# Gathers of the third edge group into places of their own, and the sums cleared by ACT, in a two-layer graph network

## The chip, the cores and the metric

One core of a Trainium2 chip. The metric is the device time of one execution in microseconds (us), here of a kernel that holds the whole program. Engines: PE is TensorE, DVE is VectorE, ACT is ScalarE, POOL is GpSimd, SP is SyncE, which issues most of the plain DMAs. POOL issues the indirect DMAs, the gathers.

## The reference

1250 nodes with 512 features each, 21250 edges sorted by their destination `dst`.

```python
h = relu(layernorm(x)); x = x + L0(h)          # relational sum, 32 edge types, 8 bases
h = relu(layernorm(x)); x = x + L1(h)          # message passing, below
# L1
edge_feat = concat([h[src], h[dst], edge_attr])            # 512 + 512 + 64
hid       = mish(edge_feat @ W1 + b1)
messages  = mish(hid @ W2 + b2)
agg       = segment_sum(messages, dst)
u         = mish(concat([h, agg]) @ W3 + b3)
out       = layernorm(h + u @ W4 + b4) * gamma + beta
```

with `mish(z) = z * tanh(softplus(z))`.

## The kernel before, in words

The program runs in stages: the first layer, `node_products` (which multiplies the nodes by the two node parts of W1 and stores the products `xa_rows` and `xb_parts` in device memory), `edge_mlp`, and `node_mlp`. The change lies in `edge_mlp` alone, and there in its first 50 us.

`edge_mlp` takes the edges in tiles of 128 and in groups of TG = 4 tiles; there are 42 groups, numbered from 0 in the code, so the *first* group is number 0 and the *third* is number 2. Each engine has a program of its own, written out by hand as steps; semaphores carry the order between them. A program has two forms, chosen by the data when it runs: a general one, and the plain one (`general` is 0) that runs here. Step j of every engine works on several groups at once: PE does the second product of group j, the first product of group j + 3 and the sums of group j - 2. The steps before step 3 are written out; from there a hardware loop runs.

For one group:

1. POOL gathers four tiles of rows of `xa_rows` (256 KB each) into X, in the slot `d % 2` of the group (`rows_of_edges`, the DMA at line 1540). It waits until the gathers of the group two before have landed (`a_in`), and until DVE has multiplied the group two before (`hid`), since that reads the same slot of X. Then it makes the "left sides" of the next group from the edge attributes (`left_sides`, lines 1568 to 1571), which need that group's attributes to have landed.
2. SP fetches the attributes and destinations (`attributes`, lines 1627 and 1629, into `ea` and `dst_b`) and one window of `xb_parts` for each tile (`windows`, line 1637, into `wx`); a window waits for PE to have read the one before in its place.
3. DVE compares destinations for the windows (`window_rows`, line 1362, four small scalar operations into `ea_n`).
4. PE makes the first product of a tile in PSUM, two matmuls (`edge_products`, lines 1125 and 1129); two banks take turns, so tile k waits for DVE's addition of tile k - 2.
5. DVE adds the gathered rows and the product into X (`preactivation`, line 1376); tile 0 waits for all four gathers.
6. ACT computes mish's factor in three passes over a group: sigmoid (line 1265), arctan (line 1276), sine (line 1281), each of 2048 elements per partition. DVE multiplies by X into U (`times`, line 1381), which releases `hid`.
7. PE transposes a tile of U (line 1139), ACT and DVE split it into a high part (line 1290) and a low part (line 1388), PE multiplies by W2 (12 matmuls, line 1151), DVE adds b2 (line 1398), and the second mish goes the same way through X2 and U2 (sigmoid at line 1271).
8. PE sums each tile over a window of nodes (line 1158), and DVE adds the window into `aggt` (line 1410), which must have been cleared (`agg_zero`).

POOL's order at the head is: gathers of group 0, left sides of groups 0 and 1, then for each d from 1 the gathers of group d and the left sides of group d + 1; behind group 2 it clears `aggt`, 5064 elements on each of 128 partitions (`clear_sums`, line 1579). DVE's order in step 0, which is the one that the third group passes through, is: low part of tile 1 of group 0; additions of tiles 0 and 1 of group 2; window rows of group 3; additions of tiles 2 and 3 of group 2; low part and second addition of group 0; the multiplication of group 1.

U2 has two slots of 2048 elements per partition, one for each parity of the group; the second is first written by the second sigmoid of group 1, which ACT does in step 2. XB (1024 elements) is used in the general form alone. Part of U2 and all of X2 share their place with the inputs of earlier matmuls, which run until 593 us.

Of the kernel before, what the change touches and what calls it, by code (L numbers as in the profile page):

```python
# [21 lines left out]
ALU = mybir.AluOpType  # L22
ACT = mybir.ActivationFunctionType
AX_X = mybir.AxisListType.X

P = 128
N = 1250
E = 21250
D = 512
KC = D // P  # L30
# [14 lines left out]
NPAD = N + WN  # L45
# [37 lines left out]
def wait(eng, sem, value):  # L83

    if not (isinstance(value, int) and value <= 0):
        eng.wait_ge(sem, value)
# [905 lines left out]
def edge_mlp(nc, st, sbuf, psum, sem, aggt, edge_weights, first_half, xa_rows, xb_parts, edge_attr,  # L992
# [17 lines left out]
    U2 = sbuf(st, "U2", [P, 2, GF])  # L1010
    XB = sbuf(st, "XB", [P, 2, D])
# [5 lines left out]
    X = sbuf(st, "X", [P, 2, GF])  # L1017
# [12 lines left out]
    pz1 = psum(st, "pz1", [P, 2, D])  # L1030
# [14 lines left out]
    z1_at = sem(st, "z1_at")  # L1045
# [3 lines left out]
    hid = sem(st, "hid")  # L1049
    sig2 = sem(st, "sig2")  # L1050
    quarter = sbuf(st, "quarter", [P, 1])
    quarter_at = sem(st, "quarter_at")
    arc2 = sem(st, "arc2")
    sin2 = sem(st, "sin2")
# [12 lines left out]
    agg_zero = sem(st, "agg_zero")  # L1067
# [11 lines left out]
    def tiles_in(i, d):  # L1079

        whole = isinstance(i, int) and i == 0 and d == GROUPS - 1
        return REAL - (GROUPS - 1) * TG if whole else TG
# [4 lines left out]
    def grp(i, d):  # L1087
        return 2 * i + d

    def tile(i, d, k):  # L1090
        return 2 * TG * i + TG * d + k

    def count(i, d, per=16):

        return per * i + per * (d // 2 + 1)

    def steps(eng, step, first, last):

        lo, hi = 3, GROUPS - 5
        hi -= (hi - lo + 1) % 2  # L1100
        for j in range(first, lo):
            step(0, j, j)
        with eng.Fori(0, (hi - lo + 1) // 2, 1) as i:
            for p in range(2):
                step(i, lo + p, None)
        for j in range(hi + 1, last + 1):
            step(0, j, j)

    def there(j, d):

        return j is None or 0 <= j + d < GROUPS
# [138 lines left out]
            eng.wait_ge(wx_in[TG - 1], 16 * GROUPS)  # L1250

    def act_program(eng, general):
        eng.wait_ge(quarter_at, 1)

        def tiles(i, d):
            return TG if general else tiles_in(i, d)

        def columns(i, d):
            return slice(0, tiles(i, d) * D)

        def sigmoid_1(i, d):
            cols = columns(i, d)
            eng.wait_ge(z1_at, tile(i, d, tiles(i, d)))
            wait(eng, t_mm, tile(i, d - 1, 0))
            eng.activation(U1[:, d % 2, cols], X[:, d % 2, cols], ACT.Sigmoid, scale=-1.0).then_inc(sig1, 1)

        def sigmoid_2(i, d):
            cols = columns(i, d)
            eng.wait_ge(z2_at, tile(i, d, tiles(i, d)))
            wait(eng, sum_mm, tile(i, d - 1, 0))  # L1270
            eng.activation(U2[:, d % 2, cols], X2[:, d % 2, cols], ACT.Sigmoid, scale=-1.0).then_inc(sig2, 1)

        def arc(u, i, d, sig, done):
            cols = columns(i, d)
            eng.wait_ge(sig, grp(i, d) + 1)
            eng.activation(u[:, d % 2, cols], u[:, d % 2, cols], ACT.Arctan).then_inc(done, 1)  # L1276

        def sine(u, i, d, arc, done):
            cols = columns(i, d)
            eng.wait_ge(arc, grp(i, d) + 1)  # L1280
            eng.activation(u[:, d % 2, cols], u[:, d % 2, cols], ACT.Sin, bias=quarter[:, :], scale=-2.0)\  # L1281
                .then_inc(done, 1)

        def hi_part(i, d, k):
            if k >= tiles(i, d):
                return
            t = tile(i, d, k)
            eng.wait_ge(t_mm, t + 1)
            wait(eng, z2_mm, t - 1)
            eng.activation(h_hi[:, k % 2, :], pt[:, k % 2, :], ACT.Identity).then_inc(hi_at, 1)  # L1290

        def last_messages():

            n = REAL - (GROUPS - 1) * TG
            s = (GROUPS - 1) % 2
            own = [slice(k * D, (k + 1) * D) for k in range(n)]
            eng.wait_ge(sum_mm, (GROUPS - 2) * TG)
            for k in range(n):
                eng.wait_ge(z2_at, (GROUPS - 1) * TG + k + 1)
                eng.activation(U2[:, s, own[k]], X2[:, s, own[k]], ACT.Sigmoid, scale=-1.0)\  # L1300
                    .then_inc(sig2, 1)
            for k in range(n):
                eng.wait_ge(sig2, GROUPS + k)
                eng.activation(U2[:, s, own[k]], U2[:, s, own[k]], ACT.Arctan).then_inc(arc2, 1)
            for k in range(n):
                eng.wait_ge(arc2, GROUPS + k)
                eng.activation(U2[:, s, own[k]], U2[:, s, own[k]], ACT.Sin, bias=quarter[:, :],
                               scale=-2.0).then_inc(sin2, 1)

        def plain_step(i, d, j):  # L1310
            if there(j, 0):
                sigmoid_1(i, d)
                arc(U1, i, d, sig1, arc1)
                sine(U1, i, d, arc1, sin1)
                for k in range(TG):
                    hi_part(i, d, k)
                sigmoid_2(i, d)
                arc(U2, i, d, sig2, arc2)
                sine(U2, i, d, arc2, sin2)

        def step(i, d, j):
            if there(j, -2) and j != GROUPS + 1:
                arc(U2, i, d - 2, sig2, arc2)
            if there(j, 0):
                hi_part(i, d, 1)
            if there(j, -2) and j != GROUPS + 1:
                sine(U2, i, d - 2, arc2, sin2)
            if there(j, 1):
                arc(U1, i, d + 1, sig1, arc1)
            if there(j, 0):  # L1330
                hi_part(i, d, 2)
            if there(j, 1):
                sine(U1, i, d + 1, arc1, sin1)
            if j == GROUPS:
                last_messages()
            elif there(j, -1):
                sigmoid_2(i, d - 1)
            if there(j, 0):
                hi_part(i, d, 3)
            if there(j, 2):  # L1340
                sigmoid_1(i, d + 2)
            if there(j, 1):
                hi_part(i, d + 1, 0)

        steps(eng, plain_step if general else step, -2, GROUPS + 1)

    def dve_program(eng, general):
        starts = [eng.alloc_register(f"l1_start{general}{k}") for k in range(TG)]
        eng.memset(quarter[:, :], HALF_PI).then_inc(quarter_at, 1)

        def tiles(i, d):
            return TG if general else tiles_in(i, d)
# [14 lines left out]
        def preactivation(i, d, k):  # L1367
            if k >= tiles(i, d):
                return
            if k == 0 and general:  # L1370
                eng.wait_ge(x_at, grp(i, d) + 1)
            if k == 0 and not general:
                eng.wait_ge(a_in[d % 2], count(i, d, 64) - 16 * (TG - tiles(i, d)))
            eng.wait_ge(z1_mm, tile(i, d, k) + 1)
            own = X[:, d % 2, k * D:(k + 1) * D]
            eng.tensor_tensor(own, own, pz1[:, k % 2, :], ALU.add).then_inc(z1_at, 1)

        def times(u, z, i, d, sine, done):
            eng.wait_ge(sine, grp(i, d) + 1)
# [150 lines left out]
    def pool_program(eng, general):  # L1530
        xb_rows = xb_parts.rearrange("n h f -> n (h f)")

        def rows_of_edges(i, d):
            s = d % 2
            if d >= 2:
                eng.wait_ge(a_in[s], count(i, d - 2, 64))
            wait(eng, hid, grp(i, d) - 1)
            for k in range(TG if general else tiles_in(i, d)):
                t = tile(i, d, k)
                eng.indirect_dma_start(X[:, s, k * D:(k + 1) * D], None, xa_rows,  # L1540
                                       bass.IndirectOffsetOnAxis(ap=src_idx[:, t:t + 1], axis=0))\
                    .then_inc(a_in[s], 16)
            if general:
                add_rows_of_nodes(i, d)
# [29 lines left out]
        def step(i, d):  # L1574
            rows_of_edges(i, d)
            left_sides(i, d + 1)

        def clear_sums():
            eng.memset(aggt[:, :, :].rearrange("p c n -> p (c n)"), 0.0).then_inc(agg_zero, 1)

        if general:
            eng.wait_ge(z3_at, Z3_LATE)
            clear_sums()
        rows_of_edges(0, 0)
        left_sides(0, 0)
        left_sides(0, 1)
        for d in range(1, GROUPS - 1):
            step(0, d)
            if d == 2 and not general:
                clear_sums()  # L1590
        rows_of_edges(0, GROUPS - 1)

        def split(raw, hi, lo, done):
# [22 lines left out]
    with nc.Block() as block:  # L1616
# [37 lines left out]
        @block.gpsimd  # L1654
        def _(eng):
            branch(eng, pool_program)
# [5 lines left out]
        @block.scalar  # L1662
        def _(eng):
            branch(eng, act_program)

        @block.vector
        def _(eng):
            branch(eng, dve_program)
# [291 lines left out]
```

## Time and profile before

| | |
|---|---|
| runs | 1484.21, 1481.87, 1476.69 us; median 1481.87 |
| the profiled execution | 1477.05 us, its span 1474.8 us |
| mean granted clock of TensorE | 0.981 |
| PE busy | 1357.0 us, 92% of the span, 7382 matmuls |
| PE weight loads busy | 1136.2 us, 77% |
| DVE busy | 1005.3 us, 68% |
| ACT busy | 862.7 us, 58% |
| POOL busy | 517.0 us, 35% |
| the edge stage | from about 574 us; its loop's even part from about 650 to 1300 us |

Times in the rows below are microseconds from the start of the span unless marked ns. "Busy" is the time in which an engine executes; a row's bracket says how long its engine had been idle before it and what ended that. L1381 is line 1381 of the kernel. The granted clock is the share of TensorE's full clock that it was given. The busy share of the whole span is an average over stages with different limits; what a wait costs is read in its stage.

### The profile page before, as it was taken

Reading aid. Unit: us, or ns where it says so; the run is one execution under the profiler, and the core shown is the slowest. Engines: PE = TensorE matmul, PEld = TensorE weight load, DVE = VectorE, ACT = ScalarE, POOL = GpSimd, SP = SyncE. Lnnn points to the kernel's source line nnn. Section 1 sums busy time; section 2 is a strip of 40 time slices with the busy share of each in tenths; the row PEclk is TensorE's granted clock in tenths of the full one; section 3 lists DMA queues with packets and bytes.
Section 4 is the critical chain, followed back from the end, with each engine's and each line's share of the span. In section 5 each row is a group of like instructions: output and inputs, shape, how many; then the busy total and the mean of one; then the engine's idle time right before and its main releaser. Section 6 shows DMA issues by size and latency. Waiting matters only on the chain. (4 is left out here: it accounts for less than half of the span.)

```text
span 1474.8 us, 23431 instructions
## 1 busy us (share of the span) xinstructions
PE 1357.0 (92%) x7382; PEld 1136.2 (77%) x7382; DVE 1005.3 (68%) x1843; ACT 862.7 (58%) x759; POOL 517.0 (35%) x536
## 2 busy tenths in 40 slices
PE   4888888999999699799999999999999999999894
PEld 2777777777777477578888888888888888888673
DVE  7777777453444765577777777777777777776347
ACT  8200000333333221688888888888888888888562
POOL 2677776130000245533333333333333333324110
PEclk9999999999999799899999999999999999999997
DMA  6677776222222565433333333333323333330402
GB/s 149 180 206 207 206 221 190 72 79 78 73 73 78 179 210 148 118 90 90 89 89 89 91 89 91 89 92 91 92 84 91 93 89 89 89 106 10 107 1 69
DMA packets 69407, 161.34 MB, mean 109 GB/s; under 512 B 13232, under 2 KB 13784, under 8 KB 69356
## 3 DMA queue, kind: packets, MB, share of 16 engines
q0 software_dynamic: 26800, 87.84, 20.9%
q1 hardware_dynamic: 42076, 72.70, 17.4%
q8 instruction: 25, 0.41, 0.1%
q10 hardware_dynamic: 480, 0.18, 0.1%
q14 instruction: 26, 0.21, 0.0%
HBM read 144.21 MB, written 16.45 MB: 109 GB/s over the span
## 5 line engine op out<-in xcount | busy, mean ns | idle before, releaser
L1540 POOL DMA_INDIRECT X<-xa_rows,src_idx x167 | 160.8, 963 | 470.5 <-DVE U L1381 422.6
L1151 PE MATMUL pz<-w_hi,h_hi 128*128 128x512 f32 x668 | 271.5, 406 | 0.0
L1151 PE MATMUL pz<-w_hi,h_lo 128*128 128x512 f32 x668 | 262.3, 393 | 0.0
L1151 PE MATMUL pz<-w_lo,h_hi 128*128 128x512 f32 x668 | 261.5, 391 | 0.0
L455 ACT ACTIVATE wb_hi<-coef 128x512 fp32r<-128x512 f32 x64 | 40.5, 632 | 353.0 <-PEq L512 209.4
L336 PE MATMUL l_ps<-S,rows 128*128 128x128 f32 x1344 | 186.3, 286 | 30.3 <-DMA rows<-h_rows,src_idx 11.1
L336 PEld LDWEIGHTS l_ps<-S,rows 128*128 128x128 f32 x1344 | 163.9, 194 | 52.7 <-issue 39.9
L1381 DVE TENSOR_TENSOR U<-U,X 128x2048 f32<-128x2048 f32 (+1 forms) x83 | 189.0, 2277 | 5.0 <-ACT U L1281 4.8
L330 POOL DMA_INDIRECT rows<-h_rows,src_idx x168 | 162.4, 967 | 58.3 <-PE l_ps L336 30.7
L1158 PEld LDWEIGHTS pg<-one,U 128*128 128x128 f32 x1336 | 166.6, 191 | 10.5 <-issue 0.3
L1388 DVE TENSOR_TENSOR h_lo<-pt,h_hi 128x512 fp32r<-128x512 f32 x167 | 115.1, 689 | 78.5 <-ACT h_hi L1290 58.6
L1281 ACT ACTIVATE U<-U,quarter 128x2048 f32<-128x2048 f32 (+1 forms) x83 | 166.0, 2000 | 0.5
L1398 DVE TENSOR_TENSOR X<-pz,b2b 128x512 f32<-128x512 f32 x167 | 114.2, 685 | 73.4 <-PE pz L1151 73.0
L1290 ACT ACTIVATE h_hi<-pt 128x512 fp32r<-128x512 f32 x167 | 98.1, 587 | 101.7 <-PE pz L1151 54.7
L1276 ACT ACTIVATE U<-U 128x2048 f32<-128x2048 f32 (+1 forms) x83 | 157.5, 1898 | 0.1
L1158 PE MATMUL pg<-one,U 128*128 128x16 f32 x1336 | 157.1, 255 | 0.0
L350 DVE TENSOR_TENSOR G<-G,l_ps 128x512 f32 x168 | 115.5, 687 | 57.4 <-PE l_ps L336 50.9
L1151 PEld LDWEIGHTS pz<-w_hi,h_lo 128*128 128x128 f32 x668 | 125.8, 188 | 29.6
L1151 PEld LDWEIGHTS pz<-w_lo,h_hi 128*128 128x128 f32 x668 | 126.5, 189 | 25.0
L1151 PEld LDWEIGHTS pz<-w_hi,h_hi 128*128 128x128 f32 x668 | 126.3, 189 | 25.0 <-DVE h_lo L1388 0.4
L523 PE MATMUL l_ps<-wb_hi,g_hi 128*125 128x512 f32 x320 | 127.9, 400 | 4.4 <-DVE g_lo L708 3.5
L705 DVE TENSOR_TENSOR wb_lo<-coef,wb_hi 128x512 fp32r<-128x512 f32 x64 | 45.7, 715 | 121.9 <-ACT wb_hi L455 121.9
(191 smaller groups left out, 2332.3 us busy)
## 6 DMA issues: line engine op xcount, KB each, us to landing
coef<-in_bases SPq DMA_DIRECT2D x64, 256.0 KB, 2.7
ea<-in_edge_attr SPq DMA_DIRECT2D x84, 128.0 KB, 2.7
wx<-xb_parts SPq DMA_DIRECT2D x168, 64.0 KB, 1.8
xb_parts<-parts_b SPq DMA_DIRECT2D x10, 448.0 KB
w1ab<-in_w SPq DMA_DIRECT2D x4, 1024.0 KB, 6.7
h_rows<-h SPq DMA_DIRECT2D x8, 448.0 KB
rows<-h_rows,src_idx POOLq DMA_INDIRECT x168, 3.7
dst_b<-in_dst_e SPq DMA_DIRECT2D x42, 64.0 KB, 2.4
```

Source lines behind the costliest of these rows:

```text
L330: eng.indirect_dma_start(rows[:, q, :], None, h0_rows, bass.IndirectOffsetOnAxis(ap=src_idx[:, t:t + 1], axis=0))\
L336: mm = eng.matmul(ps[:, bank, c * NB * WN:(c + 1) * NB * WN], rows[:, q, c * P:(c + 1) * P], S[:, q, :, :].rearrange("p b n -> p (b n)"), ...
L350: return eng.tensor_tensor(window, window, ps[:, bank, :].rearrange("p (m n) -> p m n", n=WN), ALU.add)
L523: mm = eng.matmul(b_ps[0:NP, k, :], a[:, s, cols], w[:, s, :], start=(m == 0 and n == 0), stop=(m == pieces - 1 and n == 2))
L1151: mm = eng.matmul(pz2[:, k % 2, :], part[:, k % 2, c * P:(c + 1) * P], w[:, c, :], start=(n == 0), stop=(n == 3 * KC - 1))
L1158: mm = eng.matmul(pg[:, k % 2, c * WN:(c + 1) * WN], U2[:, s, k * D + c * P:k * D + (c + 1) * P], one[:, s, k, :], start=True, stop=True)
L1276: eng.activation(u[:, d % 2, cols], u[:, d % 2, cols], ACT.Arctan).then_inc(done, 1)
L1281: eng.activation(u[:, d % 2, cols], u[:, d % 2, cols], ACT.Sin, bias=quarter[:, :], scale=-2.0)\
L1381: eng.tensor_tensor(u[:, d % 2, cols], u[:, d % 2, cols], z[:, d % 2, cols], ALU.mult)\
L1388: eng.tensor_tensor(h_lo[:, k % 2, :], pt[:, k % 2, :], h_hi[:, k % 2, :].bitcast(F32), ALU.subtract).then_inc(lo_at, 1)
L1398: eng.tensor_tensor(X2[:, d % 2, k * D:(k + 1) * D], pz2[:, k % 2, :], b2b[:, :], ALU.add)\
L1540: eng.indirect_dma_start(X[:, s, k * D:(k + 1) * D], None, xa_rows, bass.IndirectOffsetOnAxis(ap=src_idx[:, t:t + 1], axis=0))\
```

## The change

`rows_of_edges` has a special case for the third group in the plain form. Its four gathers go to `third_home(k)`: tiles 0 and 1 to the upper half of the second slot of U2, tiles 2 and 3 to XB. They no longer wait for `hid`. DVE's addition reads them there and writes X as before; it waits for `hid` of the first group itself. ACT's second sigmoid of the second group waits until those additions are done. The clearing of `aggt` leaves POOL's program; ACT does it as the first instruction of its program, as a copy of a column of zeros (`none`) spread over 5064 elements, behind a second small memset of DVE.

```diff
+    none = sbuf(st, "none", [P, 1])
...
+    def third_group(i, d):
+        return isinstance(i, int) and i == 0 and d == 2
+
+    def third_home(k):
+        return U2[:, 1, (2 + k) * D:(3 + k) * D] if k < 2 else XB[:, k - 2, :]
...
     def act_program(eng, general):
-        eng.wait_ge(quarter_at, 1)
+        eng.wait_ge(quarter_at, 2)
+        eng.activation(aggt[:, :, :].rearrange("p c n -> p (c n)"), none[:, :].to_broadcast([P, KC * NPAD]),
+                       ACT.Copy).then_inc(agg_zero, 1)
...
             wait(eng, sum_mm, tile(i, d - 1, 0))
+            if isinstance(i, int) and i == 0 and d == 1 and not general:
+                eng.wait_ge(z1_at, tile(0, 3, 0))
             eng.activation(U2[:, d % 2, cols], X2[:, d % 2, cols], ACT.Sigmoid, scale=-1.0).then_inc(sig2, 1)
...
         eng.memset(quarter[:, :], HALF_PI).then_inc(quarter_at, 1)
+        eng.memset(none[:, :], 0.0).then_inc(quarter_at, 1)
...
-            own = X[:, d % 2, k * D:(k + 1) * D]
-            eng.tensor_tensor(own, own, pz1[:, k % 2, :], ALU.add).then_inc(z1_at, 1)
+            own = rows = X[:, d % 2, k * D:(k + 1) * D]
+            if third_group(i, d) and not general:
+                rows = third_home(k)
+                eng.wait_ge(hid, 1)
+            eng.tensor_tensor(own, rows, pz1[:, k % 2, :], ALU.add).then_inc(z1_at, 1)
...
-            wait(eng, hid, grp(i, d) - 1)
+            apart = third_group(i, d) and not general
+            if not apart:
+                wait(eng, hid, grp(i, d) - 1)
             for k in range(TG if general else tiles_in(i, d)):
                 t = tile(i, d, k)
-                eng.indirect_dma_start(X[:, s, k * D:(k + 1) * D], None, xa_rows,
+                home = third_home(k) if apart else X[:, s, k * D:(k + 1) * D]
+                eng.indirect_dma_start(home, None, xa_rows,
...
-        def clear_sums():
-            eng.memset(aggt[:, :, :].rearrange("p c n -> p (c n)"), 0.0).then_inc(agg_zero, 1)
-
         if general:
             eng.wait_ge(z3_at, Z3_LATE)
-            clear_sums()
...
             step(0, d)
-            if d == 2 and not general:
-                clear_sums()
```

## Rows read from the trace of the kernel before

**Rows 1.** Stages: each engine's busy us (instructions), granted clock, DMA share, GB/s.

```profile
600.00:610.00 10.00, 6.02 (x23) 4.63 (x22) 3.16 (x4) 4.21 (x4) 6.78 (x8) 0.75 0.49 144
...
700.00:900.00 200.00, 200.00 (x1145) 171.96 (x1144) 155.86 (x287) 175.22 (x133) 69.31 (x77) 1.00 0.32 90
```

**Rows 2.** Waits from 596 to 660: us in total, times, the longest.

```profile
POOL X L1540 <- DVE U L1381: 31.3, 4, 11.3
...
DVE X L1376 <- DMA X<-xa_rows,src_idx: 9.6, 4, 4.8
```

**Rows 3.** Timeline of POOL at the head: start, us, operation, count, idle before.

```profile
585.41 0.99 POOL L1540 DMA_INDIRECT X<-xa_rows,src_idx  x1 [0.16 <-issue]
...
594.75 0.61 POOL L1568 CAST ea_hl<-ea 128x512 fp32r<-128x512 f32 x1 [4.58 <-DMA dst_b<-in_dst_e]
...
596.00 1.28 POOL L1571 TENSOR_TENSOR ea_hl<-ea,ea_n 64x512 fp32r<-64x512 f32 x1
602.22 0.98 POOL L1540 DMA_INDIRECT X<-xa_rows,src_idx  x1 [4.94 <-DVE U L1381]
...
609.44 4.32 POOL L1579 MEMSET aggt<- 128x5064 f32 x1
619.76 0.99 POOL L1540 DMA_INDIRECT X<-xa_rows,src_idx  x1 [6.00 <-DVE U L1381]
```

**Rows 4.** Timeline of DVE at the head.

```profile
574.92 0.06 DVE L1349 MEMSET quarter<- 128x1 f32 x1 [1.12 <-PEq L778]
...
585.85 0.87 DVE L1362 TENSOR_SCALAR ea_n<-dst_b,win_node 32x128 fp32r<-32x128 int32 x4
...
595.42 1.28 DVE L1376 TENSOR_TENSOR X<-X,pz 128x512 f32<-128x512 f32 x2 [1.59 <-DMA X<-xa_rows,src_idx]
...
599.18 2.28 DVE L1381 TENSOR_TENSOR U<-U,X 128x2048 f32<-128x2048 f32 x1
...
604.16 0.69 DVE L1388 TENSOR_TENSOR h_lo<-pt,h_hi 128x512 fp32r<-128x512 f32 x1 [0.16 <-ACT h_hi L1290]
609.69 1.28 DVE L1376 TENSOR_TENSOR X<-X,pz 128x512 f32<-128x512 f32 x2 [4.85 <-DMA X<-xa_rows,src_idx]
611.01 3.28 DVE L1362 TENSOR_SCALAR ea_n<-dst_b,win_node 32x128 fp32r<-32x128 int32 x4
614.32 1.29 DVE L1376 TENSOR_TENSOR X<-X,pz 128x512 f32<-128x512 f32 x2
...
616.72 2.28 DVE L1381 TENSOR_TENSOR U<-U,X 128x2048 f32<-128x2048 f32 x1
```

**Rows 5.** Timeline of PE at the head.

```profile
607.15 0.39 PE L1151 MATMUL pz<-w_hi,h_lo 128*128 128x512 f32 x1
610.43 0.50 PE L1125 MATMUL pz<-wc_hi,ea_hl 128*128 128x512 f32 x1 [2.90 <-DVE X L1376]
...
613.21 0.63 PE L1151 MATMUL pz<-w_lo,h_hi 128*128 128x512 f32 x1
...
627.93 0.50 PE L1125 MATMUL pz<-wc_hi,ea_hl 128*128 128x512 f32 x1 [0.99 <-DVE X L1376]
```

**Rows 6.** Timeline of ACT at the head.

```profile
588.11 1.28 ACT L1265 ACT_TABLE_LOAD   x1 [18.64 <-DVE X L1376]
...
611.65 0.60 ACT L1290 ACTIVATE h_hi<-pt 128x512 fp32r<-128x512 f32 x1 [5.72 <-PE pt L1139]
...
613.56 2.00 ACT L1281 ACTIVATE U<-U,quarter 128x2048 f32<-128x2048 f32 x1
```

**Rows 7.** Timeline of SP's DMA queue: the attributes of groups three and four.

```profile
587.92 1.17 SPq L1627 DMA_DIRECT2D ea<-in_edge_attr  x2
...
598.35 1.12 SPq L1627 DMA_DIRECT2D ea<-in_edge_attr  x2
```

**Rows 8.** Line 1362 from 610.9 to 611.2: duration ns min/median/max, first and last start.

```profile
L1362 DVE TENSOR_SCALAR ea_n<-dst_b,win_node x1: 2824/2824/2824, 611.0 to 611.0; 32x128 fp32r<-32x128 int32 x1
```

**Rows 9.** Groups of ACT: clearing of G in the first layer, busy us and mean ns.

```profile
L418 ACT ACTIVATE G<-zero 128x5120 f32<-128x5120 f32 x1 | 4.5, 4473 | 0.0
```

## The prediction

> **What bounds the kernel now.** I read the stages first [rows 1]: in the loop of the edge stage TensorE is busy for all 200 of 200 us at a granted clock of 1.00, so a change there must shorten TensorE's own work, and this one doesn't. At the head of the stage, from 600 to 610 us, TensorE is busy 6.02 us of 10, at a granted clock of 0.75. So the head, some 50 us of the span of 1474.8, is the only place where a wait can be removed.
>
> The waits of the head say which [rows 2]: POOL waits 31.3 us in four turns for DVE's multiplication into U (line 1381) before it issues gathers (line 1540), and DVE in turn waits 9.6 us for gathers to land. The timelines give the chain for the third group. POOL has finished the left sides of that group at 597.28 (596.00 + 1.28), then sits 4.94 us until the first group's multiplication, 599.18 to 601.46, has read X, and issues the four gathers from 602.22 [rows 3]. DVE adds them from 609.69, after 4.85 us idle [rows 4]. TensorE, which issued the last matmul of the first group's first tile at 607.15, starts the edge product of tile 2 at 610.43, after 2.90 us idle [rows 5]; behind the pause its matmuls take 0.63 instead of 0.39 us, the lower of its two clock levels.
>
> What follows the edge product sets the next gathers. ACT's high part comes 1.22 us after it, at 611.65, its sine at 613.56, 3.13 us after it, and that ends at 615.56 [rows 6]. DVE could multiply then, but starts only at 616.72 [rows 4]: its window rows (line 1362), queued between the tiles, took 3.28 us from 611.01 to 614.29, where the second group's took 0.87. One instruction of the four took 2824 ns [rows 8] and ended at 613.83; POOL's clearing of the sums ran from 609.44 to 613.76 [rows 3]. POOL then waits 6.00 us for that multiplication to issue the fourth group's gathers at 619.76, and TensorE waits for these in turn (0.99 us at 627.93) [rows 5].
>
> **The change part by part.**
>
> *Gathers of the third group.* The wait for the first multiplication goes; the one for the first group's landing stays and was met long before, since the first group's sums had fed the sigmoid by 588.11 [rows 6]. POOL reaches the gathers at 596.00 + 1.28 + 0.16 (the gap before the second group's first gather) = 597.44 instead of 602.22: 4.8 us earlier. All four DMAs move, 1 MB, and on POOL they keep their place between the left sides of groups three and four. On SP nothing is moved, but the fourth group's attributes are issued from 598.35 [rows 7], now in the middle of the gathers. From first gather to DVE's addition the third group took 609.69 - 602.22 = 7.5 us with no attributes beside it; the second took 595.42 - 585.41 = 10.0 us with attributes from 587.92 [rows 3, 4, 7]. So the addition may start between 604.9 and 607.5; the second group is the nearer case for the attributes, but it also had more window transfers beside it. DVE is free from 604.85 [rows 4].
>
> TensorE needs its 0.74 us after the addition starts (610.43 - 609.69) and is itself busy until 607.5 (607.15 + 0.39). So the edge product starts at 607.5 in the first case and 608.2 in the second, instead of 610.43: its idle 2.90 us falls to 0 or 0.7. With the 5.13 us from there to the end of the sine, the second multiplication can start at 612.6 or 613.3.
>
> *Clearing the sums.* Off POOL, it frees DVE's window rows. DVE's chain from the addition is then 1.32 to the window rows, 0.9 for them, 1.2 for two more tiles, 0.6 each for a low part and a second addition: 4.6 us, so it is ready at 609.5 to 612.1, before the sine. With the window rows still at 3.28 it would be ready at 611.9 to 614.5, and the second multiplication would start at 612.6 to 614.5. The Trainium skill (SBUF — State Buffer, Who interferes with whom) says that a DVE instruction with at most one SBUF input, outside the two-port modes, does not contend with GpSimd; taken for this one, moving the clearing would be worth nothing and the late end of the gain would be 2.2 us instead of 3.4. The row speaks against that reading here: 2824 ns that end 0.07 us after the clearing [rows 3, 8]; the same section counts scalar operations among those that can take the shared ports.
>
> On ACT the clearing is one activation of 5064 elements. The nearest row, the same kind of clearing over 5120 elements, is 4473 ns [rows 9], and the bound below is the 4.32 of POOL. It starts behind two memsets of DVE, of which the one that is there now ran at 574.92 [rows 4], and ends before 580; ACT does nothing until 588.11, when it loads the sigmoid's table [rows 6]. The cover is 8 us and the cost nothing; a table load of 1.28 us before it would be covered too. If the cover were gone it would cost 4.5 us.
>
> *Small waits.* DVE's memset of `none` stands in a wait for attributes, and costs nothing. DVE's wait for the first multiplication is for its own earlier work. ACT's wait ahead of the second group's second sigmoid is for additions that end by 616, and that sigmoid comes after the third step of the head: nothing.
>
> *Sum.* The second multiplication starts at 612.6 to 613.3 instead of 616.72: 3.4 to 4.1 us earlier, and the fourth group's gathers with it. TensorE reaches its next wait, at 627.93, about 16.5 us after the edge product [rows 5]; from 607.5 that is 624.0 even if the stretch at the lower clock stays, so its shift there is again about 3.9. Everything behind hangs on these two, and the loop, where TensorE is the bound, keeps the shift. I take 3.8 us. The profiled execution took 1477.05 us around a span of 1474.8, so 1473.2 for one like it; the median of the runs shown is 4.8 us higher, 1481.87, so 1478.1 there.
>
> **Rivals.**
>
> *The gathers gain less.* They would now be generated on POOL beside DVE's multiplication from 599.18 to 601.46, and no gather of the trace lies beside one, since each waited for it. If POOL is held for all of its 2.28 us, the addition starts at 607.2 to 609.7, the edge product at 608.0 to 610.4, and the gain is 3.6 down to 1.2 us: 1478.3 to 1480.7. The Trainium skill (the same section) has a DVE instruction with two SBUF inputs contend with a GpSimd instruction that reads SBUF. For it: that multiplication has two such inputs. Against it: a gather's own row is 0.98 or 0.99 us in each of the three turns shown [rows 3], beside whatever DVE did then. Chance 0.14.
>
> *Given back.* The shift is lost before the loop, because a later group is limited by another transfer, or the loop's own rhythm takes it up: no gain, 1482. Against it: the waits of groups four and five hang on the same multiplications, which move along. The same time would come if the third group started no earlier. Chance 0.09.
>
> *Slower: the fourth group's attributes come late.* They share the DMA engines with the early gathers, and DVE's window rows for that group stand between tile 1 and tile 2 of the third group. The second group's attributes, issued from 587.92 beside gathers, reached POOL at 594.75, 6.8 us later [rows 3, 7]; so 605.2 now, before DVE gets there at 606.2 at the earliest. It decides from a landing at 613.4, where the window rows would end at 614.29 as now; past that each microsecond costs one, and a landing 23 us after the issue (621) makes the kernel 7.4 us slower, 1489. Nothing in the trace took a third of that. Chance 0.03.
>
> *Much faster.* If the other three pauses before the loop (0.99 us at 627.93 and two like it) and the stretch at the lower clock all went too, up to 8 us: 1474. Against it: the fourth and fifth groups' gathers still wait as before. Chance 0.04.
>
> **How the numbers follow.** The forecast, 3.4 to 4.1 us, has the remaining 0.70. The runs shown spread from 1476.69 to 1484.21, 5.2 below and 2.3 above their median; that is more than the gain. The range goes from 1478.1 - 0.3 - 5.2, less a little for the much faster case, 1472, to 1480.7 + 2.3 = 1483. What a measurement can tell from no change is about 0.5%, 7.4 us. By the cases alone a gain over that has 0.04; the spread of the runs can make 3.8 read as over 7.4 about one time in eight, so faster 0.16, slower 0.03, within it 0.81.
>
> **What would show it.** The third group's first gather near 597.4, its addition by 607.5, TensorE's pause before the edge product under 1 us, the window rows of the fourth group near 0.9 us, no clearing on POOL and one of some 4.4 us on ACT before 580, the fourth group's gathers near 616, the loop's first full stretch some 4 us earlier and the span with it. The forecast is wrong if the addition comes later than 609, if the pause moves to the next edge product and grows there, or if the loop's period differs.

## The result and the profile after

| | before | after |
|---|---|---|
| median of 20 runs, us | 1480.25 (1476.69 to 1484.27) | 1477.72 (1473.84 to 1480.17) |
| ratio, 95% interval | | 0.9976 (0.9967 to 0.9984) |
| the profiled execution, us | 1477.05 | 1477.70 |
| its span, us | 1474.8 | 1475.5 |

The change makes the kernel 0.24% faster, 1480.25 x 0.0024 = 3.6 us, with an interval of 2.4 to 4.9 us; the two medians alone differ by 2.5 us, which lies within it. The forecast was 3.8 us and 1478.1. The two profiled executions alone would hide it, as their spans differ by +0.7. So both are read here from a point that the change can't have moved: DVE's first memset of the edge stage, 574.92 us in the profile of before [rows 4] and 576.90 in the one after. "At 38.2" below is a time in us from that point; the lines of the profiles keep the times from the start of the span.

The timelines of the head, after. POOL first:

```profile
597.58 0.61 POOL L1587 CAST ea_hl<-ea 128x512 fp32r<-128x512 f32 x1 [5.20 <-DMA dst_b<-in_dst_e]
598.14 0.60 POOL L1588 CAST ea_n<-ea 64x512 fp32r<-64x512 f32 x1
598.82 1.31 POOL L1590 TENSOR_TENSOR ea_hl<-ea,ea_n 64x512 fp32r<-64x512 f32 x1
600.29 0.99 POOL L1559 DMA_INDIRECT U<-xa_rows,src_idx  x1 [0.16 <-issue]
601.59 0.96 POOL L1559 DMA_INDIRECT U<-xa_rows,src_idx  x1 [0.30 <-issue]
602.85 1.91 POOL L1559 DMA_INDIRECT XB<-xa_rows,src_idx  x1 [0.30 <-issue]
605.07 0.95 POOL L1559 DMA_INDIRECT XB<-xa_rows,src_idx  x1 [0.30 <-issue]
...
618.18 0.98 POOL L1559 DMA_INDIRECT X<-xa_rows,src_idx  x1 [9.63 <-DVE U L1397]
```

The third group's gathers start right behind its left sides, at 23.4 instead of 27.3 [rows 3], and go to U2 and XB; the fourth group's follow at 41.3 instead of 44.8. One gather of the third group takes 1.91 us where all other gathers of the edge stage take 0.95 to 0.99. DVE and PE:

```profile
576.90 0.06 DVE L1361 MEMSET quarter<- 128x1 f32 x1 [1.12 <-PEq L778]
...
601.65 2.28 DVE L1397 TENSOR_TENSOR U<-U,X 128x2048 f32<-128x2048 f32 x1
...
609.12 1.28 DVE L1392 TENSOR_TENSOR X<-U,pz 128x512 f32<-128x512 f32 x2 [1.80 <-DMA XB<-xa_rows,src_idx]
610.43 0.87 DVE L1375 TENSOR_SCALAR ea_n<-dst_b,win_node 32x128 fp32r<-32x128 int32 x4
...
615.14 2.29 DVE L1397 TENSOR_TENSOR U<-U,X 128x2048 f32<-128x2048 f32 x1 [1.32 <-ACT U L1293]
...
649.46 0.21 DVE L1426 TENSOR_TENSOR aggt<-aggt,pg 128x64 f32 x1
```

```profile
610.08 0.40 PE L1133 MATMUL pz<-wc_hi,ea_hl 128*128 128x512 f32 x1
...
612.13 0.39 PE L1159 MATMUL pz<-w_lo,h_hi 128*128 128x512 f32 x1
...
626.48 0.50 PE L1133 MATMUL pz<-wc_hi,ea_hl 128*128 128x512 f32 x1 [1.65 <-DVE X L1392]
```

The third group's addition comes at 32.2 instead of 34.8, the window rows take 0.87 instead of 3.28 us, and the second group's multiplication comes at 38.2 instead of 41.8 [rows 4], now behind ACT's sine. TensorE goes into the edge product (610.08) without a pause, where it had waited 2.90 us, and the matmuls behind it stay at 0.39 us, the higher clock level [rows 5]. Its next wait, 0.99 us before, has grown to 1.65. ACT's timeline shows the clearing:

```profile
577.03 4.43 ACT L1262 ACTIVATE aggt<-none 128x5064 f32<-128x5064 f32 x1 [5.58 <-DVE none L1362]
581.47 1.28 ACT L1275 ACT_TABLE_LOAD   x1
591.51 1.92 ACT L1275 ACTIVATE U<-X 128x2048 f32<-128x2048 f32 x1 [8.76 <-DVE X L1392]
```

It takes 4.43 us and is followed by 8.76 us of idle time.

### The profile page after: what moved, and what is told of

Same layout as the page of the kernel before. It is cut to its first block and busy times, and to the rows that moved or that the text cites. A ratio compares the mean times of both kernels' runs of the same rounds, so it can differ in the third digit from the quotient of the medians.

```text
span 1475.5 us, 23434 instructions
## 1 busy us (share of the span) xinstructions
PE 1360.2 (92%) x7382; PEld 1138.9 (77%) x7382; DVE 1006.9 (68%) x1844; ACT 867.3 (59%) x760; POOL 513.3 (35%) x535
## 5 line engine op out<-in xcount | busy, mean ns | idle before, releaser
L1559 POOL DMA_INDIRECT X<-xa_rows,src_idx x163 | 156.9, 963 | 467.7 <-DVE U L1397 420.7
```

Of the source, the lines that this page charges most:

```text
L1559: eng.indirect_dma_start(home, None, xa_rows, bass.IndirectOffsetOnAxis(ap=src_idx[:, t:t + 1], axis=0))\
```

## The experiments

Each is set against the kernel before on the same chip. The table has, in us from DVE's first memset of the stage: the third group's first gather, DVE's addition of it, the second group's multiplication (M), the first addition into the sums (S, where the loop's even part begins).

| kernel | gather | addition | M | S | ratio (interval) |
|---|---|---|---|---|---|
| before | 27.30 | 34.77 | 41.80 | 76.64 | |
| before, again | 27.20 | 34.69 | 41.72 | 76.62 | |
| after | 23.39 | 32.22 | 38.24 | 72.56 | 0.9976 (0.9967 to 0.9984) |
| after, again | 22.21 | 31.22 | 37.63 | 72.31 | |
| gathers alone | 22.96 | 31.61 | 38.65 | 73.53 | 0.9977 (0.9964 to 0.9989) |
| clearing alone | 27.59 | 35.08 | 40.99 | 76.05 | 0.9991 (0.998 to 1.0003) |
| clearing four times | 22.43 | 32.07 | 40.57 | 75.57 | |
| gathers first | 15.68 | 30.46 | 38.15 | 72.86 | |
| fourth group too | 22.72 | 31.49 | 38.54 | 72.01 | 0.9962 (0.9947 to 0.9978) |
| fifth group too | 22.17 | 31.17 | 37.49 | 68.68 | 0.9942 (0.9924 to 0.996) |

**The gathers alone.** POOL clears the sums behind the third group's left sides, as before:

```diff
-        eng.wait_ge(quarter_at, 2)
-        eng.activation(aggt[:, :, :].rearrange("p c n -> p (c n)"), none[:, :].to_broadcast([P, KC * NPAD]),
-                       ACT.Copy).then_inc(agg_zero, 1)
+        eng.wait_ge(quarter_at, 1)
...
             step(0, d)
+            if d == 2 and not general:
+                clear_sums()
```

> The third group's gathers go to their own places as in the change, but POOL clears the sums behind the third group's left sides, as before. All times from DVE's first memset of the edge stage; the second group's multiplication starts 41.80 us after it in the kernel before and 38.24 in the changed one, the first addition into the sums 76.64 and 72.56. Theory A (both parts feed that multiplication): POOL's clearing, now from about 608.6 to 612.9 on the changed kernel's clock, again holds one of the fourth group's window rows until it ends, so that DVE is ready 0.9 us later than in the changed kernel: multiplication at 39.1, first addition into the sums near 73.4, gain over the kernel before about 2.7 to 3.2 us, ratio 0.998. Rival B (the clearing was hidden and the gathers are everything): multiplication at 38.2, first addition at 72.6, ratio 0.9976.

POOL's clearing, DVE's window rows and multiplication, and ACT's sine in its timelines:

```profile
609.90 4.33 POOL L1594 MEMSET aggt<- 128x5064 f32 x1
```

```profile
611.47 3.29 DVE L1371 TENSOR_SCALAR ea_n<-dst_b,win_node 32x128 fp32r<-32x128 int32 x4
...
617.19 2.28 DVE L1393 TENSOR_TENSOR U<-U,X 128x2048 f32<-128x2048 f32 x1
```

```profile
614.89 2.01 ACT L1290 ACTIVATE U<-U,quarter 128x2048 f32<-128x2048 f32 x1
```

The clearing ends at 614.23 and the window rows, again 3.29 us, at 614.76. M is 38.65 and S 73.53: theory A, though M alone could not tell, as 38.65 lies between the two theories and the changed kernel's own two profiles differ by 0.6. What tells is S, later by 1.0 to 1.2, and the order at M: DVE multiplies right behind its own work, 0.29 us after the sine has ended at 616.90, where in the changed kernel it waits for the sine. The loss in M is 0.4 to 1.0 us against the two profiles of the changed kernel, of which this kernel's timeline shows 0.3 as the window rows' own; 0.9 was expected. The gathers alone bring 3.1 us at both points. The ratios don't tell the two kernels apart; the timelines do.

**The clearing alone.** The third group's gathers stay in X and wait:

```diff
     def third_group(i, d):
-        return isinstance(i, int) and i == 0 and d == 2
+        return False
```

> ACT clears the sums at the head of the stage, the third group's gathers wait and land in X as before. Theory A: the window rows take 0.9 instead of 3.28 us, DVE is ready 4.6 us after the third group's first addition (34.8), the sine ends at 40.6, so the second group's multiplication starts at 40.7 instead of 41.80: gain 1.1 us, first addition into the sums at 75.5, ratio 0.9992. Rival B: multiplication at 41.8, no gain, ratio 1.000. If ACT's copy brings the sigmoid's table load forward, the load stands right behind the clearing here too and the first sigmoid starts 1.3 us earlier after its additions than in the kernel before.

The window rows fall to 0.87 us and M comes at 40.99, 0.8 us earlier, S 0.6 earlier; the ratio's interval holds both no gain and the expected 0.9992. So the clearing's share is real in the timeline: 0.7 to 0.8 us at M against the two profiles of the kernel before, where 1.1 was expected; the sine ended 0.3 us later here than in the kernel before (40.96 against 40.64). The table load stands behind the clearing here too, 4.6 us after the first memset, and no longer behind the wait for the additions.

**Each kernel once more.** No edit.

> The kernel before once more, for a second profile. If the head of the stage is steady, the second group's multiplication starts at 41.8 and the first addition into the sums comes at 76.6 (each within 0.5). If the lower clock at the last products before the node stage (0.39 us a matmul there before, 0.63 in the changed kernel's profile) is chance, it may show here too.

> The changed kernel once more, for a second profile. Multiplication at 38.2 and first addition into the sums at 72.6 (each within 0.5) if the head is steady. If DVE's first multiplication holds POOL, the gather that starts under it takes about 1.9 us again; if that was chance, all four take 0.95. If ACT's clearing slows SP's second attribute DMA, it takes about 2.3 us again (1.1 before). The matmuls of the last products before the node stage take 0.63 us again if the change moves them into a lower clock, 0.39 if that was chance.

The head is steady: M within 0.6 and S within 0.3 us for each kernel, against a difference of some 4. TensorE's pause before the third group's edge product is 1.68 us in the second profile of the kernel before, not 2.90, as its own work ended later; the edge product itself comes at 35.4 and 35.5 in the two. The third gather of the changed kernel is slow again:

```profile
596.07 1.04 POOL L1559 DMA_INDIRECT U<-xa_rows,src_idx  x1 [0.16 <-issue]
597.41 0.96 POOL L1559 DMA_INDIRECT U<-xa_rows,src_idx  x1 [0.30 <-PE pz L1137]
598.67 2.37 POOL L1559 DMA_INDIRECT XB<-xa_rows,src_idx  x1 [0.30 <-issue]
601.34 0.96 POOL L1559 DMA_INDIRECT XB<-xa_rows,src_idx  x1 [0.30 <-issue]
```

```profile
597.92 2.28 DVE L1397 TENSOR_TENSOR U<-U,X 128x2048 f32<-128x2048 f32 x1
```

The gather of 2.37 us starts under the multiplication, which ends at 600.20, and ends 0.84 us after that, at 601.04; in the first profile the multiplication ended at 603.93 and the gather 0.83 us later. SP's second attribute DMA took 1.11 us this time, so its 2.33 in the first profile was not the clearing's doing. The last products before the node stage ran at the lower clock level in the changed kernel's profile, with matmuls of 0.63 instead of 0.39 us; the kernel before has that too in its second profile:

```profile
1373.47 0.63 PE L72 MATMUL pz<-w3a_lo,ht_late 128*125 128x512 f32 x1
```

From POOL's last instruction of the edge stage (line 1597 of the kernel before) to ACT's first of the node stage (line 1806) the kernel before took 18.4 and 19.9 us in its two profiles, the changed one 21.6 and 21.7, and the kernel with the gathers first 18.4. The other variants lie between 19.9 and 21.8, so the length is not tied to the change alone; whether the change makes a long one more frequent is not shown by two profiles of each. This border hid the gain in the two spans of the table above: 4.1 us were still there at POOL's last instruction of the edge stage (787.44 against 783.33 from the first memset), of which 3.2 went at that border and the later start of the stage took 2.0 more.

**The clearing four times over**, which computes the same zeros each time:

```diff
+        for again in range(4):
+            wait(eng, agg_zero, again)
+            eng.activation(aggt[:, :, :].rearrange("p c n -> p (c n)"), none[:, :].to_broadcast([P, KC * NPAD]),
+                           ACT.Copy).then_inc(agg_zero, 1)
```

> The changed kernel with the clearing done four times over on ACT (the same zeros, 17.7 instead of 4.4 us). The forecast's cover: in the changed kernel ACT is idle for 8.76 us between the table load behind the clearing and the first sigmoid, and the first sine ends 3.0 us before DVE multiplies. Three more clearings are 13.3 us: 4.5 past the cover, 1.5 past the slack behind it, so the first group's multiplication starts near 26.3 instead of 24.75 us after DVE's first memset, and the second group's near 39 to 40 instead of 38.24. If the cover were not what hides it, it would be 13 us later.

```profile
576.76 17.85 ACT L1264 ACTIVATE aggt<-none 128x5064 f32<-128x5064 f32 x4 [5.58 <-DVE none L1364]
594.63 1.28 ACT L1277 ACT_TABLE_LOAD   x1
595.92 1.91 ACT L1277 ACTIVATE U<-X 128x2048 f32<-128x2048 f32 x1
```

The first group's multiplication moves to 26.48 (26.3 expected), now behind ACT's sine, and M to 40.57, 0.6 later than the 39 to 40 expected. Thirteen microseconds of added work cost 2.3 to 2.9 at M: the cover is what the forecast named. In this kernel the four gathers of the third group all start before that late multiplication, the last one 0.24 us before it, and none is slow.

**The gathers first.** POOL issues the third group's gathers ahead of its left sides:

```diff
         def step(i, d):
-            rows_of_edges(i, d)
+            if d != 2 or general:
+                rows_of_edges(i, d)
+            if d == 1 and not general:
+                rows_of_edges(i, 2)
             left_sides(i, d + 1)
```

> The changed kernel with the third group's gathers issued on POOL ahead of that group's left sides, right behind the second group's gathers: they start near 15.8 instead of 23.4 us after DVE's first memset of the stage, and none lies under DVE's first multiplication (24.75). If that multiplication is what made one gather take 1.91 us, all four take 0.95 to 0.99 here. Theory A: nothing further is gained, since TensorE had no pause left before the third group's edge product: multiplication of the second group at 38.2, or later if the second group's landing and the attributes suffer from the early gathers. Rival: the landing at 32.2 still held something, and the multiplication comes up to 1 us earlier.

```profile
592.24 0.95 POOL L1559 DMA_INDIRECT U<-xa_rows,src_idx  x1 [0.31 <-issue]
593.50 0.96 POOL L1559 DMA_INDIRECT U<-xa_rows,src_idx  x1 [0.30 <-issue]
594.76 0.96 POOL L1559 DMA_INDIRECT XB<-xa_rows,src_idx  x1 [0.30 <-issue]
596.03 0.96 POOL L1559 DMA_INDIRECT XB<-xa_rows,src_idx  x1 [0.30 <-issue]
```

With no multiplication beside them all four take 0.95 to 0.96 us, and the addition comes at 30.5. M is 38.15, as without the edit: theory A. The held gather costs the changed kernel nothing, since TensorE is not ready for the edge product before 32.6 to 33.2.

**The fourth group too, then the fifth.** The fourth group's gathers go to the first slot of U2, the fifth group's to the third group's places:

```diff
-        return isinstance(i, int) and i == 0 and d == 2
+        return isinstance(i, int) and i == 0 and d in (2, 3)
...
-    def third_home(k):
+    def third_home(d, k):
+        if d == 3:
+            return U2[:, 0, k * D:(k + 1) * D]
...
+            elif d == 3:
+                eng.wait_ge(z3_at, Z3_LATE)
+            elif d == 4:
+                eng.wait_ge(z1_at, tile(0, 3, 0))
```

The second of the two kernels has (2, 3, 4) in the first line, and it alone the branch for d == 4. DVE's additions and ACT's second sigmoids wait for each other as for the third group.

> The changed kernel, and the fourth group's gathers too go to a place of their own (the first slot of U2, idle until the first group's second sigmoid) and no longer wait for the second group's multiplication. Theory A (what is late at the head is always the next group's landing): the gathers start right behind the fourth group's left sides, 9 us earlier, the pause of 1.65 us before the edge product at 49.6 (from DVE's first memset of the stage) goes, all behind it comes 1.65 us earlier: third group's multiplication at 53.1 instead of 54.7, first addition into the sums at 70.9 instead of 72.6, ratio to the kernel before 0.9965. Rival B (TensorE or ACT sets the head by now): first addition at 72.6, ratio 0.9976.

> As the kernel with the fourth group too, and the fifth group's gathers go to the third group's places, which are free again. Theory A: the pause of 0.64 us before the edge product of the fifth group goes as well: first addition into the sums at 70.3, ratio 0.996. Rival B: the second group's second sigmoid, which now waits for the fifth group's additions, or TensorE's other pauses take its place: 70.9, as without it.

PE's waits in the kernel with the fourth group too, from 620 to 650 us:

```profile
635.74 0.66 PE L1149 MATMUL pt<-ident,U 128*128 128x128 f32 x4 [1.13 <-DVE h_lo L1406]
644.05 0.50 PE L1135 MATMUL pz<-wc_hi,ea_hl 128*128 128x512 f32 x1 [1.74 <-DVE X L1394]
```

The pause of 1.65 us before the fourth group's edge product is gone, and the multiplication behind it is 0.9 to 1.6 us earlier than in the two profiles of the changed kernel (third group's multiplication at 53.17), but the fifth group's gathers, which still wait for that multiplication, take 9.0 us to their addition instead of 8.0 and 8.4, and TensorE waits 1.74 us for them instead of 0.64 and 1.13. S gains 0.3 to 0.6 us only: neither theory's number. With the fifth group's gathers out of the wait too, only one pause behind the third group's edge product is left:

```profile
633.24 0.66 PE L1149 MATMUL pt<-ident,U 128*128 128x128 f32 x4 [1.13 <-DVE h_lo L1406]
```

and S comes at 68.68, 3.6 to 3.9 us before the changed kernel's, where 2.3 was expected; 0.1 to 0.75 of it was there at M already. That version beats both kernels: ratio 0.9942, 8.6 us faster than the kernel before, and its interval lies wholly below the changed kernel's, though the two were timed against the kernel before and not against each other. Why the fifth group's landing took up to a microsecond longer in the first of the two stays open.

## Why the prediction was right, and where it missed

**Bound.** The loop keeps its rhythm: TensorE busy 200.00 of 200 us from 700 to 900 before and after; what changed lies within the first 75 us of the stage.

**Gathers.** Forecast 22.5 from the first memset (597.44), measured 23.4 and 22.2. The addition was to come at 30.0 to 32.6 (604.9 to 607.5) and came at 32.2 and 31.2, the pause before the edge product to fall to 0 to 0.7 us, and it fell to none.

**The step that missed: POOL beside the multiplication.** I put a hold of the gathers down as a rival with 0.14, and argued against it that a gather's row is 0.98 or 0.99 us in each turn. In each profile of a kernel in which a gather started under the first group's multiplication, one gather took 1.91 to 2.37 us instead of 0.95. So the hold is real. It cost 1.0 to 1.4 us of the 2.28 that I had priced, about what was left of the multiplication when the gather started; that it took nothing from the gain is TensorE's doing, as the run with the gathers first shows. The rows that I used as evidence had no multiplication beside them, and could not speak.

**Clearing.** The window rows went from 3.28 to 0.87 us with POOL's clearing gone, in two kernels, and stayed at 3.29 with it. The Trainium skill's sentence (SBUF — State Buffer, Who interferes with whom) on DVE instructions with at most one SBUF input would have left them slow; the trace decides against reading them so. On ACT the clearing took 4.43 us, by the row of 4473 ns for 5120 elements about what was to be expected, and cost nothing.

**Sum.** M was to come 3.4 to 4.1 us earlier: 3.6 in the first profile, 4.1 in the second pair (41.72 - 37.63). By the experiments the gathers bring 3.1 us of it, and what is left for the clearing is 0.5 to 1, with single profiles 0.6 apart. S came 4.1 to 4.3 us earlier; the timed gain of 3.6 us, interval 2.4 to 4.9, holds both that and the 3.8 that I took. That the measured median, 1477.72, lies so near to 1478.1 is partly luck: I took 3.8 from the median of three runs, 1481.87, and the twenty have 1480.25, from which 3.8 gives 1476.5.

**The rivals.** Given back: the next pause did grow, by 0.66 us, but TensorE reached it 4.1 us earlier than before and left it 3.4 us earlier; nothing was lost. In the second pair the pause grew by 0.22 us and TensorE left it 4.2 us earlier. I had let TensorE's own work set the shift there, 3.9; it was there early, and the fourth group's landing set it. Slower: the fourth group's attributes were there when DVE came to the window rows, which ran directly behind the additions. Much faster: not by this change, but the waits named there, of the fourth and fifth groups, are what the last two kernels took out.

## What to carry to other kernels

A gather that waits for a reader of its buffer can go to any place that is idle for that long, if the first reader can take it from there; look for what is late next, since the pause taken from one group came back in part at the next, and about half of the 8 us at S needed two groups more. A clearing on GpSimd is not free beside DVE's small scalar operations, nor is the subtraction of the left sides: in the changed kernel one instruction of the third group's window rows took 1.28 instead of 0.27 us beside it. Look for one instruction in a group whose end is that of POOL's. When two profiles differ by chance elsewhere, compare them from a point just ahead of the change.

## What the hardware showed that I had not expected

A multiplication of two SBUF tensors on DVE held the issue of an indirect DMA on POOL: 1.91 and 2.37 us in the changed kernel's two profiles, and the gather ended 0.83 and 0.84 us after the multiplication. A gather that had started 0.06 or 0.51 us before it took 0.96. DVE's addition of b2, which has one of its two inputs in PSUM, held none: in the changed kernel's first profile 37 gathers of the edge stage started with more than 0.3 us of one still to run, and none took over 0.98. The Trainium skill (SBUF — State Buffer, Who interferes with whom) has such an instruction contend with GpSimd's reads, and infers that descriptor generation is spared. The rows agree with the first, and for an indirect gather not with the second; which part of the gather's issue was held they don't show.

With a plain copy ahead of it on ACT, the sigmoid's table load of 1.28 us ran before the wait for the sigmoid's input, at 4.6 us, where in the kernel before it ran behind the wait, at 13.2 [rows 6]. That cost or gained nothing here, because DVE's own order set the first multiplication.
